# The masked query and key copies of self-attention on GpSimd instead of VectorE

### What does this kernel compute?

```python
# x is (16, 56, 128), ctx is (16, 1500, 96)
def _L0_attn_ref(x, W_qkv, b_qkv, W_out, b_out):
    ...
    qkv = x @ W_qkv + b_qkv
    q, k, v = jnp.split(qkv, 3, axis=2)
    q = q.reshape(B, N, H, d)
    k = k.reshape(B, N, H, d)
    v = v.reshape(B, N, H, d)
    energy = jnp.einsum('bqhe,bkhe->bqhk', q, k)
    attn = jax.nn.softmax(energy, axis=-1) / sqrt(E)
    out = jnp.einsum('bihv,bvhd->bihd', attn, v)
    out = out.reshape(B, N, E)
    return out @ W_out + b_out
...
x = x + _L0_attn_ref(_layernorm(x, axis=-1), ...)
x = x + _L0_xattn_ref(_layernorm(x, axis=-1), ctx_768, ...)
x = x + _L0_ffn_ref(_layernorm(x, axis=-1), ...)
```

### What does the change do?

The entry `masks` leaves VectorE's table, and GpSimd makes the same eight copies for pairs 1 to 7, after its bias addition for that pair. Pair 0 stays with VectorE. The semaphore that TensorE waits for is the same one.

```diff
-        DVE_STEPS = [{..., 'qkv': 5, 'masks': 6, 'S0': 9, ...
+        DVE_STEPS = [{..., 'qkv': 5, 'S0': 9, ...
...
+            def masks(q):
+
+                pool.wait_ge(qkv_ready, q + 1)
+                pool.wait_ge(es_ready, 2 * q)
+                for j in range(QJ):
+                    pool.tensor_scalar(qb[:, :, :, j, :], qs[:, :, :, 0:N], quadmask[:, j:j + 1], None, ALU.mult)
+                for g in range(H // QJ):
+                    ins = pool.tensor_scalar(kb[:, :, g, :, :].rearrange("c a b n -> c a (b n)"), kT[:, :, :],
+                                             groupmask[:, g:g + 1], None, ALU.mult)
+                ins.then_inc(q_masked, 1)
+
             for q in range(PAIRS):
                 rstd(q, 0)
                 if q == 0:
                     pool.wait_ge(bias_ready, 1)
                 add_bias(q)
+                if q > 0:
+                    masks(q)
                 rstd(q, 1)
```

More of the change, by code:

```diff
@@ L349, in decoder_layer @@
         ACT_STEPS = [{'o0': 1, 'o1': 2, 'c1': 0, 'c2': 1, 'xT': 2, 'qkv': 4, 'exp': 12, 'cs': 14, 'PT0': 13, 'PT1': 15, 'aoT': 19, 'c0': 23}, {'o0': 0, 'o1': 1, 'c1': 4, 'c2': 5, 'x1T': 1, 'q0': 3, 'q1': 4, 'q2': 6, 'q3': 14, 'cs': 10, 'c0': 18}]
-        DVE_STEPS = [{'stats1': 0, 'norm1': 0, 'qkv': 5, 'masks': 6, 'S0': 9, 'S1': 11, 'cs0': 21, 'cs1': 16, 'PV': 17, 'y': 22, 'norm2': 23}, {'x1T': 2, 'q0': 3, 'q1': 4, 'q2': 10, 'q3': 20, 'cs0': 12, 'cs1': 14}]
+        DVE_STEPS = [{'stats1': 0, 'norm1': 0, 'qkv': 5, 'S0': 9, 'S1': 11, 'cs0': 21, 'cs1': 16, 'PV': 17, 'y': 22, 'norm2': 23}, {'x1T': 2, 'q0': 3, 'q1': 4, 'q2': 10, 'q3': 20, 'cs0': 12, 'cs1': 14}]
         def due(steps, b, place):
```

### Where does the old version spend its time?

The page is one execution under the profiler, slowest core; times in us unless marked ns, Lnnn a source line. Parts: engine busy times, 40 slices in busy tenths (PEclk is TensorE's granted clock), DMA queues, the critical chain, the costliest instruction groups (busy, mean ns, idle before and its releaser), DMA issues.

```text
span 735.3 us, 19373 instructions
## 1 busy us (share of the span) xinstructions
PE 708.6 (96%) x7844; PEld 533.4 (73%) x7844; DVE 600.2 (82%) x1288; ACT 527.2 (72%) x1060; POOL 42.6 (6%) x78
## 2 busy tenths in 40 slices
PE   8899999999999999999999999999999999997897
PEld 5546777777777777777777777777777777555596
DVE  5668979997999799979897989798979795239943
ACT  3528788878887888788879887988798878314231
POOL 1000000000000000000000000000020000112200
PEclk9979999999999999999999999999999999999999
DMA  6200081001000000000000000000000000100001
GB/s 161 83 4 30 2 247 47 2 2 34 32 2 2 33 32 3 2 34 33 1 2 34 34 1 2 34 34 2 1 2 2 2 2 2 32 1 0 2 1 27
DMA packets 9164, 18.40 MB, mean 25 GB/s; under 512 B 1003, under 2 KB 4595, under 8 KB 9076
## 3 DMA queue, kind: packets, MB, share of 16 engines
q1 hardware_dynamic: 8148, 17.00, 7.5%
q10 hardware_dynamic: 928, 0.15, 0.2%
HBM read 16.24 MB, written 0.46 MB: 23 GB/s over the span
## 4 chain that ended last, share of the span: by engine, by line
PE 64%; DVE 27%; ACT 3%; issue 2%; DMA 2%; POOL 0%; SPq 0%; DVEq 0%
DVE mx L1309 12%; DVE plo L1323 8%; PE bank L685 8%; PE bank L686 7%; PE bank L687 7%; PE bank L663 5%; PE bank L704 5%; PE bank L706 5%; PE bank L705 5%; PE bank L885 3%; PE bank L612 2%; PE bank L636 2%; DMA cf<-in_ctx 2%; PE bank L627 2%; PE bank L671 1%
## 5 line engine op out<-in xcount | busy, mean ns | idle before, releaser
L1121 ACT ACTIVATE prob<-bank 125x512 f32<-125x512 f32 (+1 forms) x384 | 209.8, 546 | 77.6 <-PE bank L687 74.7
L1323 DVE TENSOR_TENSOR plo<-prob,phi 125x512 f16<-125x512 f32 (+1 forms) x384 | 236.5, 621 | 32.8 <-ACT phi L1123 28.8
L1309 DVE TENSOR_REDUCE mx<-bank 128x1 f32<-128x500 f32 x336 | 217.6, 670 | 6.5 <-PE bank L663 6.1
L1123 ACT ACTIVATE phi<-bank 125x512 f16<-125x512 f32 (+1 forms) x384 | 209.3, 545 | 0.0
L704 PE MATMUL bank<-cs,phi 125*128 125x97 f16 x1344 | 205.5, 207 | 0.9 <-DVE plo L1323 0.9
L706 PE MATMUL bank<-cs,plo 125*128 125x97 f16 x1344 | 204.6, 206 | 0.0
L705 PE MATMUL bank<-cs,phi 125*128 125x96 f16 x1344 | 204.1, 206 | 0.0
L705 PEld LDWEIGHTS bank<-cs,phi 125*128 125x128 f16 x1344 | 130.7, 97 | 30.6
L704 PEld LDWEIGHTS bank<-cs,phi 125*128 125x128 f16 x1344 | 129.9, 97 | 29.0 <-DVE plo L1323 11.6
L685 PE MATMUL bank<-qhi,cT 97*125 97x512 f16 (+1 forms) x384 | 140.4, 366 | 0.7 <-ACT qhi L1047 0.5
L686 PE MATMUL bank<-qlo,cT 96*125 96x512 f16 (+1 forms) x384 | 135.9, 354 | 0.0
(11 more groups left out here) (234 smaller groups left out, 870.8 us busy)
## 6 DMA issues: line engine op xcount, KB each, us to landing
cf<-in_ctx SPq DMA_DIRECT2D x16, 562.5 KB
fc<-in_L_ffn_fc2s SPq DMA_DIRECT2D x1, 2048.0 KB, 19.8
wkv<-in_L_xattn_Wkv SPq DMA_DIRECT2D x2, 384.0 KB, 10.5
wq<-in_L_xattn_Wq SPq DMA_DIRECT2D x1, 512.0 KB, 5.2
wproj<-in_L_xattn_Wproj SPq DMA_DIRECT2D x1, 512.0 KB, 15.4
x1p<-x SPq DMA_DIRECT2D x2, 224.0 KB
out<-res SPq DMA_DIRECT2D x2, 224.0 KB, 2.7
xin<-in_x SPq DMA_DIRECT2D x1, 224.0 KB
```

What stands on the lines that cost most here:

```text
L1121: act.activation(prob[i % 3][:, 0:HW[g]], src, ACT.Exp).then_inc(prob_ready, 1)
L1123: act.activation(phi[i % 3][:, 0:HW[g]], src, ACT.Exp).then_inc(phi_ready, 1)
L1309: dve.tensor_reduce(mx[:, j // GROUPS, j % GROUPS:j % GROUPS + 1], mx_bank(b, j)[:, 0:GW], X, ALU.max).then_inc(mx_done, 1)
L1323: dve.tensor_tensor(plo[i % 3][:, 0:HW[g]], prob[i % 3][:, 0:HW[g]], phi[i % 3][:, 0:HW[g]], ALU.subtract).then_inc(plo_ready, 1)
```

### How fast was the old version?

| what | value |
|---|---|
| median of three runs | 738.56 us (738.41 to 743.31) |
| the profiled execution | 737.01 us, span 735.3 us |
| mean granted TensorE clock | 0.991 |
| PE busy | 708.6 us (96%) |
| DVE busy | 600.2 us (82%) |
| ACT busy | 527.2 us (72%) |
| POOL busy | 42.6 us (6%) |

### Did it help?

The edit cost 8.1% of the run time.

| | before | after |
|---|---|---|
| median | 738.48 us (737.23 to 743.31, 5 runs) | 798.26 us (795.97 to 803.44, 5 runs) |
| ratio of after to before | | 1.0805, 95% interval 1.0763 to 1.0846 |
| the profiled execution | 737.01 us, span 735.3 us | 803.44 us, span 801.7 us |
| mean granted TensorE clock | 0.991 | 0.944 |
| DVE busy | 600.2 us | 593.9 us |

The kernel is 60 us slower. VectorE's busy time fell by 6.3 us, GpSimd's rose by 57.3 us. The profiled execution of the changed kernel is the slowest of its five.

A forecast was written before the change was run, and what follows sets the result against it. It took a coupled VectorE, TensorE and ScalarE pipeline, VectorE fullest, with TensorE's in-order queue waiting at S0. Seven pairs losing 1.4 us each, about 10 us on 738.6, gave 748 us, 8 in 10 between 738 and 758.

The forecast's parts named there:

- the price of a copy: GpSimd's masked copies: 0.35 to 0.45 us each, scaled from its f32 to f16 copy; eight about 3.2 us if undisturbed.
- the share of the wait that is lost: At S0 in each pair: 1.4 us lost, VectorE's relief counted, from a weight load some 2.6 us late.
- where 4.6 were forecast: GpSimd's eight copies in a pair: start at about 510.2 us, end near 514.8 with 1 to 2 us added.
- where 2.6 were forecast: TensorE's first S0 weight load, before at 512.23 us: some 2.6 us later, as it waits for all eight copies.
- TensorE catches up only partly: After the S0 stall: VectorE's 2.3 us of work in hand hides part from it, but ScalarE and VectorE starve with TensorE.
- The relief of VectorE: VectorE's masked copies before S0: about 1.7 us of its time removed per pair, seven times.
- its rival, 732 us: GpSimd's f16 copies take half the estimate, VectorE's freed time returns about 1 us per pair; no separate chance given.
- The 1 to 2 us that the prediction added: GpSimd's eight copies before S0: 1 to 2 us more per pair because VectorE's plo subtractions slow GpSimd.

### Why was the prediction wrong?

The prediction said slower, 748 us, between 738 and 758 us. The kernel took 798.26 us. The direction and the place were right: VectorE's masked copies became GpSimd's, TensorE's queue stands at S0 until the last is done, and the loss recurs in each of seven pairs. Three terms of the sum were too small: the price of a copy, the share of the wait that is lost, and the clock, which was no term at all.

- **The main cause: the copies take 8.2 us per pair on GpSimd, and the whole wait for them is on the path.** The change raised TensorE's time without a weight load ahead of S0, the first scores of self-attention, from 0.44 to 6.73 us in a pair, and the pair from 73.73 to 81.79 us. With filler matmuls ahead of the wait, which kept TensorE's clock at 1.00, a pair still took 79.95 us, 6.2 more than before. With the same copies made by GpSimd for nobody, a pair took 0.25 us more than before: it is the wait that costs and not the work.
- **The step that failed first was the price of one copy.** The prediction scaled it from GpSimd's cast of f32 to f16, 1310 ns for 1024 columns, to 0.35 to 0.45 us. That scaling was good for a cast: 256 columns of one took 395 ns at least. But a masked copy is a tensor_scalar, and on the same 256 columns that took 914 ns. In the changed kernel the key copies took 917 and the query copies 1158 ns in the mean. So the copies ended 8.2 us after their start, where 4.6 were forecast, and TensorE loaded S0's weights 6.3 us later than before, where 2.6 were forecast.
- **The step "TensorE catches up only partly" was wrong too.** It took 1.4 us lost for 2.6 us of delay, VectorE's relief counted in, on the argument that VectorE's work in hand hides some. With only the key copies on GpSimd, TensorE stood 2.77 us longer, and in the pair in which its clock stayed at 1.00 the pair grew by 2.72 us. With all eight copies and the clock kept up it was 6.2 us for 6.3. The loss is one for one, at both sizes.
- **The clock was no term at all.** After the wait TensorE works at a granted clock of 0.50, in the pair looked at until almost 4 us after S0 has begun. Keeping it busy through the wait took the kernel from 798.26 to 782.1 us and a pair from 81.79 to 79.95 us: 1.84 us per pair, 13 us over seven.
- **The relief of VectorE was right to be kept small, but the 1 us per pair of its rival, 732 us, was too much.** With no masked copies for pairs 1 to 7 on any engine (S0 and S1 use those of pair 0) the kernel took 736.95 us, a ratio of 0.9973 (0.9939 to 1.0008), and a pair was 0.22 us shorter; VectorE then waited longer for ScalarE's phi. Even copies that cost no time would have brought almost nothing.
- **Contention between VectorE and GpSimd is real and was not the cause.** With the copies made by both engines and GpSimd's read by nobody, the key copies took 1332 ns instead of 917, yet the kernel took 741.48 us, a ratio of 1.0048, and a pair 0.25 us more. The most that such unread work of GpSimd cost in any run was 1.23 us per pair, for 14.6 us of it, well under the 8.06 us of the change. The 1 to 2 us that the prediction added to the copies for contention were about right for a running VectorE (10.3 us for the eight against 8.2), but in the changed kernel VectorE soon stands still and so is out of the way.

The sum by measured terms: 6.2 us of wait and 1.84 us of clock make the 8.06 us per pair, and seven pairs make 56.4 us of the 59.8. The other 3 us stay open. Five runs of the kernel before differ by 6 us and five of the changed one by 7. Between the two profiled executions the spans differ by 66.4 us: 8.1 lie ahead of the bias addition for pair 1, 48.4 in the six pairs measured, and 9.9 behind the last bias addition, where the seventh wait stands.

### What carries over to other kernels?

Before work moves to another engine, ask whose queue waits for its result and by when. Here there were about 2 us between the inputs and the use, and no amount of spare time on the new engine makes up for a result that is late in another engine's in-order queue. Take the price of the move from the same operation on that engine: a row of a different operation, even on the same number of columns, was off by a factor of 2.3. And a wait of some microseconds on a busy TensorE can cost more than its length, when the clock is low as the work goes on: it did in every pair with 6.7 us of wait that was measured, and in five of six with 3.2 us. Whether GpSimd's copies would be free with S0 later in TensorE's queue was not tried.

### What did the runs show of the hardware?

- On GpSimd, for 128 x 256, the least times were 394 ns for a copy, 395 for a cast, 604 for a tensor_tensor addition in f32, 844 for tensor_scalar by a constant and 914 by a per-partition scalar. The one-input multiplication is dearer than the two-input addition. f16 brings next to nothing over f32 (914 against 938 ns).
- A gap of 3.2 us in TensorE's weight loads was followed by a stretch at a granted clock of 0.50 in one pair (a pair of 78.1 us) and not in another of the same execution (76.45 us).
- GpSimd beside a running VectorE was slowed by almost half (1332 against 917 ns), while VectorE's plo kept its mean of 621 ns. VectorE's own eight masked copies took 1.76 us instead of 1.53 beside it, and 2.27 us beside a longer mix of GpSimd work.
